# Convolution of a state-space layer: B and C of four sequences in one bank, and the turned tokens copied by ScalarE

### What is the reference?

```python
zxbcdt = u @ W_in.T
z0 = zxbcdt[..., :D_INNER]                       # 256 columns
x0 = zxbcdt[..., D_INNER:2 * D_INNER]            # 256
xBC = zxbcdt[..., 3 * D_INNER:3 * D_INNER + D_XBC]   # 256 of x, 16 of B, 16 of C
xBC_c = conv_general_dilated(xBC_c, conv_w, padding=[(D_CONV - 1, 0)], feature_group_count=D_XBC)  # 4 taps a channel
xBC = _silu(transpose(xBC_c) + conv_b)
x, Bm, Cm = xBC[..., :D_INNER], xBC[..., D_INNER:D_INNER + D_STATE], xBC[..., D_INNER + D_STATE:]
...                                              # scan over time: h = dA*h + dt*x*B ; y = h.C + D*x
mlp_skip = _silu(z0) * x0
return concatenate([mlp_skip, y], axis=-1) @ W_out.T
```

### What was edited?

B and C get banks and taps apart from x. For four sequences, B is projected into the four quarters (32 rows each, 16 of them zero) of one bank, in the next iteration C into the same bank; ScalarE and VectorE then do the taps on 128 rows, and the silu writes straight to `b_all` and `c_all`. B of four sequences is turned by four transposes and copied at once to `b_tokens`, which the state sums now read. The turned tokens of x are copied by ScalarE in place of VectorE, two tiles (a full bank) at a time. VectorE's first product comes between the second and the third tap. The loops run over one iteration more. Of the old lines, most that were only renumbered are left out here.

```diff
-C0 = [("conv_w", 3 * TAPS), ("conv_b", 3), ("gamma", 2), ("beta", 2), ("b_gate", 2)]
+C0 = [("conv_w", 4 * TAPS), ("conv_b", 4), ("gamma", 2), ("beta", 2), ("b_gate", 2)]
...
 def skip_conv_phase(nc, core, w_zx, w_out, w_xbc, conv_w, conv_b):
...
-        summed = sb("summed", [P, 2, 3, SEQ])
+        summed = sb("summed", [P, 2, 2, SEQ])
+        summed_bc = sb("summed_bc", [P, SEQ])
...
-        b_act = sb("b_act", [NSTATE, SEQ])
...
+        ps_z, ps_x0, ps_out, ps_xbc, ps_bc, ps_turn = core.bank[0], core.bank[1], core.bank[2], core.bank[3:5], core.bank[5], core.bank[6:8]
+        def quad_due(n, lag):
+            m, j = divmod(n - lag, TILES)
+            return m if j == 0 and 0 <= m < BATCH // TILES else None
...
             @block.tensor
...
                 pe.wait_ge(core.late_in, 16)
                 def project_z(n, k):
...
                     wait(pe, s.silu_z_done, 2 * n + k)
...
+                    nc.tensor.matmul(ps_z[:, :], w_zx[:, 2 * k * P:(2 * k + 1) * P], core.xnT[:, n * SEQ:(n + 1) * SEQ],
+                                     start=True, stop=True).then_inc(s.z_mm, 1)
                 def project_x0(n, k):
...
                     wait(pe, s.skip_done, 2 * n + k)
...
+                    nc.tensor.matmul(ps_x0[:, :], w_zx[:, (2 * k + 1) * P:(2 * k + 2) * P], core.xnT[:, n * SEQ:(n + 1) * SEQ],
+                                     start=True, stop=True).then_inc(s.x0_mm, 1)
                 def project_conv(n, m):
...
+                    wait(pe, s.first_tap, 2 * (n - 1) + m + 1)
+                    wait(pe, s.taps_done, 6 * (n - 1) + 4 + m + 1)
+                    nc.tensor.matmul(ps_xbc[m][:, :], w_xbc[:, m * P:(m + 1) * P], core.xnT[:, n * SEQ:(n + 1) * SEQ],
+                                     start=True, stop=True).then_inc(s.xbc_mm, 1)
+                def project_bc(m, which):
+                    at = 2 * m + which
+                    if which == 0:
+                        wait(pe, s.b_kept, m)
+                    wait(pe, s.bc_taps, PAD * at)
+                    for j in range(TILES):
+                        n = m * TILES + j
+                        last = nc.tensor.matmul(ps_bc[QUAD * j:QUAD * (j + 1), :], w_xbc[:, 2 * P + QUAD * which:2 * P + QUAD * (which + 1)],
+                                                core.xnT[:, n * SEQ:(n + 1) * SEQ], start=True, stop=True, tile_position=(0, QUAD * j))
+                    last.then_inc(s.bc_mm, 1)
+                def turn_b(m):
+                    pe.wait_ge(s.bc_silu, 2 * m + 1)
+                    pe.wait_ge(s.bc_taps, PAD * (2 * m + 2))
+                    for c in range(TILES):
+                        last = nc.tensor.transpose(ps_bc[:, c * P:(c + 1) * P], core.b_all[:, m, c * P:(c + 1) * P], core.ident[:, :])
+                    last.then_inc(s.b_turned, 1)
                 def out(n):
                     pe.wait_ge(s.skip_done, 2 * n + 2)
...
                                                     skip_group_check=True)
                     last.then_inc(s.out_mm, 1)
...
+                def turn(n, half):
+                    pe.wait_ge(s.silu_done, 2 * n + 2)
+                    wait(pe, s.kept, 2 * (n - 1) + half + 1)
+                    for c in range(2):
                         for k in range(2):
...
-                        nc.tensor.transpose(ps_turn[c % 2][:, INNER:INNER + NSTATE], b_act[:, c * P:(c + 1) * P],
-                                            core.ident[0:NSTATE, 0:NSTATE]).then_inc(s.turned, 1)
...
+                            at = (2 * half + c) * P
+                            last = nc.tensor.transpose(ps_turn[half][:, c * INNER + k * P:c * INNER + (k + 1) * P],
+                                                       x_act[:, k, at:at + P], core.ident[:, :])
+                    last.then_inc(s.turned, 1)
+                for n in range(BATCH + 1):
+                    if n < BATCH:
+                        project_conv(n, 0)
+                        project_conv(n, 1)
+                        project_z(n, 0)
+                        project_x0(n, 0)
+                    for which in range(2):
+                        if (m := quad_due(n, which)) is not None:
+                            project_bc(m, which)
+                    if (m := quad_due(n, 2)) is not None:
+                        turn_b(m)
+                    if n:
                         out(n - 1)
...
+                    if n < BATCH:
+                        project_z(n, 1)
+                    if n:
+                        turn(n - 1, 0)
+                    if n < BATCH:
+                        project_x0(n, 1)
+                    if n:
+                        turn(n - 1, 1)
             @block.scalar
             def _(act):
+                def first_tap(n, m):
+                    act.wait_ge(s.xbc_mm, 2 * n + m + 1)
+                    wait(act, s.silu_done, 2 * (n - 2) + m + 1)
+                    nc.scalar.activation(summed[:, n % 2, m, :], ps_xbc[m][:, :], ACT.Identity, bias=conv_b[:, m:m + 1],
+                                         scale=conv_w[:, TAPS * m + PAD:TAPS * m + TAPS]).then_inc(s.first_tap, 1)
+                def first_tap_bc(m, which):
+                    at = 2 * m + which
+                    act.wait_ge(s.bc_mm, at + 1)
+                    wait(act, s.bc_silu, at)
+                    nc.scalar.activation(summed_bc[:, :], ps_bc[:, :], ACT.Identity, bias=conv_b[:, 2 + which:3 + which],
+                                         scale=conv_w[:, TAPS * (2 + which) + PAD:TAPS * (3 + which)]).then_inc(s.bc_first, 1)
+                def silu_bc(m, which):
+                    act.wait_ge(s.bc_taps, PAD * (2 * m + which + 1))
+                    to = core.c_all if which else core.b_all
+                    nc.scalar.activation(to[:, m, :], summed_bc[:, :], ACT.Silu).then_inc(s.bc_silu, 1)
+                def keep_b(m):
+                    act.wait_ge(s.b_turned, m + 1)
+                    nc.scalar.activation(core.b_tokens[:, m, :, :].rearrange("p c d -> p (c d)"), ps_bc[:, :], ACT.Copy).then_inc(s.b_kept, 1)
                 def silu_of_z(n, k):
                     act.wait_ge(s.z_mm, 2 * n + k + 1)
                     wait(act, s.skip_done, 2 * (n - 1) + k + 1)
                     nc.scalar.activation(silu_z[:, k, :], ps_z[:, :], ACT.Silu).then_inc(s.silu_z_done, 1)
...
+                def silus(n):
+                    wait(act, s.turned, 2 * n)
                     for m in range(2):
...
-                    nc.scalar.activation(b_act[:, :], summed[0:NSTATE, u, 2, :], ACT.Silu)
...
-                    nc.scalar.activation(core.b_all[rows, n // TILES, :], summed[0:NSTATE, u, 2, :], ACT.Silu)
-                    nc.scalar.activation(core.c_all[rows, n // TILES, :], summed[32:32 + NSTATE, u, 2, :],
...
+                        act.wait_ge(s.taps_done, 6 * n + 4 + m + 1)
+                        nc.scalar.activation(x_act[:, m, :], summed[:, n % 2, m, :], ACT.Silu).then_inc(s.silu_done, 1)
+                def keep(n, half):
+                    act.wait_ge(s.turned, 2 * n + half + 1)
+                    t = n * TILES + 2 * half
+                    nc.scalar.activation(core.x_tokens[:, t:t + 2, :].rearrange("p t d -> p (t d)"), ps_turn[half][:, :],
+                                         ACT.Copy).then_inc(s.kept, 1)
+                for n in range(BATCH + 1):
+                    if n < BATCH:
+                        first_tap(n, 0)
+                        first_tap(n, 1)
+                        silu_of_z(n, 0)
+                    if n:
+                        silus(n - 1)
+                    for which in range(2):
+                        if (m := quad_due(n, which + 1)) is not None:
+                            silu_bc(m, which)
+                        if (m := quad_due(n, which)) is not None:
+                            first_tap_bc(m, which)
+                    if n < BATCH:
+                        silu_of_z(n, 1)
+                    if (m := quad_due(n, 2)) is not None:
+                        keep_b(m)
+                    if n:
+                        keep(n - 1, 0)
+                        keep(n - 1, 1)
             @block.gpsimd
             def _(pool):
                 nc.clear_and_free_semaphores(core.front_sems)
-                nc.gpsimd.memset(core.x_tokens[:, :, INNER + NSTATE:], 0.0)
                 for t in range(NT):
...
+                    pool.wait_ge(s.kept, t // 2 + 1)
                     nc.gpsimd.tensor_tensor(core.x_end[:, t, :].rearrange("p (h d) -> p h d", h=HEADS),
...
+                                            core.x_tokens[:, t, :].rearrange("p (h d) -> p h d", h=HEADS),
                                             core.w_end[:, t, :].unsqueeze(2).to_broadcast([P, HEADS, HDIM]), ALU.mult)
             @block.vector
             def _(dve):
-                dve.sem_inc(s.kept, 2)
                 def multiply(n, k):
                     if k == 0:
                         wait(dve, s.out_mm, n)
...
                 def add(n):
```

(134 more changed lines are left out.)

2 lines of the change are left out of this document (removed).

### What did one profiled run look like?

The page is one execution under the profiler, slowest core; times in us unless marked ns, Lnnn a source line. Parts: engine busy times, 40 slices in busy tenths (PEclk is TensorE's granted clock), DMA queues, the critical chain, the costliest instruction groups (busy, mean ns, idle before and its releaser), DMA issues. The chain is left out here.

```text
span 790.8 us, 21406 instructions
## 1 busy us (share of the span) xinstructions
PE 666.9 (84%) x7915; PEld 504.5 (64%) x7915; DVE 529.0 (67%) x1516; ACT 439.9 (56%) x1284; POOL 335.3 (42%) x418
## 2 busy tenths in 40 slices
PE   1889999987889859999998678888875899939995
PEld 0448777772555537777777355666664588739995
DVE  2465565634888767688875579899995466425663
ACT  0362555543565546787854079999994444314442
POOL 1000100000212226467777477676781276634543
PEclk9999999997999975899999589999996799979998
DMA  7277756557000022222200000000002700028662
GB/s 234 54 167 147 134 130 129 109 150 202 0 1 0 2 72 80 66 70 67 70 14 1 0 15 21 18 21 17 21 20 95 229 24 31 34 74 255 173 172 59
DMA packets 50359, 62.84 MB, mean 79 GB/s; under 512 B 5566, under 2 KB 30400, under 8 KB 50128
## 3 DMA queue, kind: packets, MB, share of 16 engines
q1 hardware_dynamic: 46960, 55.10, 26.9%
q0 software_dynamic: 3296, 6.37, 2.4%
HBM read 49.50 MB, written 12.40 MB: 78 GB/s over the span
## 5 line engine op out<-in xcount | busy, mean ns | idle before, releaser
L1364 ACT ACTIVATE at_probs<-banks,at_least 128x96 f32<-128x96 f32 (+1 forms) x512 | 122.9, 393 | 21.7 <-DVE at_least L1402 11.3
L210 PEld LDWEIGHTS banks<-w,f_gated 128*128 128x128 f32 x576 | 73.0, 192 | 26.2 <-issue 23.6
L199 PE MATMUL banks<-xnT,w 128*128 128x512 f32 x144 | 77.3, 636 | 2.6 <-ACT f_gated L303 2.6
L210 PE MATMUL banks<-w,f_gated 128*128 128x128 f32 x576 | 73.2, 275 | 0.0
L303 ACT ACTIVATE f_hidden<-banks 128x512 f32<-128x512 f32 x64 | 37.9, 597 | 56.5 <-PE banks L199 56.2
L946 ACT ACTIVATE ss_decays<-ss_cum_spread,minus_cum 128x64 f32<-128x64 f32 x256 | 64.3, 341 | 7.6 <-DVE ss_weights L1000 7.5
L1411 DVE STREAM_TRANSPOSE at_probsT<-at_probs 128x768 f32<-128x768 f32 x64 | 62.0, 968 | 5.7 <-ACT at_probs L1364 5.7
L1285 PE MATMUL banks<-at_k_pairs,at_q_heads 64*128 64x192 f32 x512 | 57.6, 350 | 2.4 <-POOL at_k_pairs L1212 2.2
L699 DVE SCALAR_TENSOR_TENSOR sc_summed<-banks,c,sc_summed 128x509 f32<-128x509 f32 (+5 forms) x72 | 50.0, 741 | 12.4 <-ACT sc_summed L630 11.0
L1786 POOL DMA_INDIRECT out<-e_y,expert_x x39 | 38.1, 978 | 43.1 <-DVE e_y L1862 43.1
L662 POOL TENSOR_TENSOR late<-x_tokens,w_end 128x256 f32<-128x256 f32 x32 | 19.0, 615 | 79.7 <-DVE x_tokens L707 79.7
(11 more groups left out here) (240 smaller groups left out, 1602.3 us busy)
## 6 DMA issues: line engine op xcount, KB each, us to landing
late<-gates_by_expert SPq DMA_DIRECT2D x14, 1024.0 KB, 13.6
expert_up<-in_w_up SPq DMA_DIRECT2D x39, 258.0 KB, 2.6
ss_cum_spread<-cum_rows SPq DMA_DIRECT2D x64, 128.0 KB, 2.8
sorted_x<-zeros SPq DMA_DIRECT2D x1, 2574.0 KB, 15.8
sorted_rows<-zeros SPq DMA_DIRECT2D x1, 2496.0 KB, 22.1
expert_x<-sorted_x SPq DMA_DIRECT2D x9, 264.0 KB, 6.5
e_residual<-sorted_rows SPq DMA_DIRECT2D x9, 256.0 KB, 4.3
x<-in_x SPq DMA_DIRECT2D x8, 256.0 KB, 6.9
```

What stands on the lines that cost most here:

```text
L199: nc.tensor.matmul(ps_up[(n * UPS + m) % 4][:, :], w_up[:, m * P:(m + 1) * P], core.xnT[:, n * SEQ:(n + 1) * SEQ], start=True, stop=True). ...
L210: last = nc.tensor.matmul(ps_down[n % 2][:, c * P:(c + 1) * P], held[:, c * P:(c + 1) * P], w_down[:, m * P:(m + 1) * P], start=(m == 0 an ...
L1364: last = nc.scalar.activation(probs[:, z % PROBS, u, g * KEYS + lo:g * KEYS + hi], ps_score(z)[:, g // 2, u, g % 2, lo:hi], ACT.Exp, bias= ...
```

### How long did it take before?

| what | before |
|---|---|
| time, median of 3 runs | 798.26 us (796.89 to 799.31) |
| the profiled execution's own time | 792.71 us |
| its span | 790.8 us |
| mean granted TensorE clock | 0.925 |
| PE busy, share of the span | 666.9 us, 84% |
| DVE busy | 529.0 us, 67% |
| ACT busy | 439.9 us, 56% |
| POOL busy | 335.3 us, 42% |

### What happened to the run time?

Change in run time: -2.6%.

The kernel after takes 777.06 us (median of 4 runs, 771.49 to 781.62), against 797.58 us before in the same session: ratio 0.9738, 95% interval 0.9682 to 0.9795, about 20.5 us less (16.4 to 25.4 by the interval). Its profiled execution took 780.02 us, with a span of 778.1 us, a granted clock of 0.910, PE busy 663.1 us, DVE 507.6, ACT 435.0 and POOL 333.9.

The account below looks back on a forecast made before the run. VectorE was taken to bound the convolution stage, about 10.4 of 11.26 us a sequence, then TensorE at about 9.5. Seven times 1.75 us less, 12 us, plus about 3 in the tail make 15: 783 us (776 to 791).

Parts of the forecast that it names:

- 15 us off the convolution stage: Convolution stage: 12 us from seven shorter periods and about 3 us from the tail, all reaching the kernel's end.
- VectorE's load: Convolution stage before: VectorE's taps, copies, products and sum, about 10.4 us, set the 11.26 us of a sequence.
- the limit only after the change: Convolution stage after: TensorE becomes the limit, 8.9 us a sequence besides B and C, with VectorE nearer 7.5.
- it waits for the silus: Convolution stage before: TensorE loses time at the turning, waiting for the copies and three small silus of B and C.
- The forecast period: Convolution stage after: one sequence takes about 9.5 us, 1.75 us less than before, seven times.
- Its eight transposes: TensorE's turning in a sequence after: eight transposes take 1.8 us, a pair at most 0.44 us.
- The output product: TensorE in each sequence of the convolution stage: the output product takes 1.95 us.
- B and C by fours, 0.65 forecast: TensorE after: two rounds of about 0.9 us and four transposes once in four sequences, some 0.65 us a sequence.
- the quarters of a bank run side by side: TensorE's projections of B and C: quarters overlap; in turn they would cost 1.3 us a sequence, near 793 us.
- the first sequence stays: Start of the convolution stage: the first sequence, at a lower clock, gains nothing.
- The last sequence with the tail: End of the convolution stage: loses the small silus and one ordered copy in each pair, about 3 us.
- The way it could have ended slower: Convolution stage: single banks and fixed orders make a round trip of 12 us, kernel 804 us; slower given 0.04.

### Why was the prediction right, and where it was not?

**The time was right; what it called the limit was not.** The prediction was 783 us (776 to 791), 15 us off the convolution stage, and the kernel takes 777.06. That it lies in the range is in part luck: the stage (from the first projection of the convolution to the first chunk sum of the stage behind it) gave 25.3 us, 10 more than the 15 forecast, and 25.3 us off the 797.58 before would have been 772.3, below the range; in the profiled executions a longer next stage took some of it back. As the limit before, the prediction gave VectorE's load: 10.4 us of taps, copies and products in a period of 11.26 us a sequence (the busy times of the stage, 50.0, 13.8, 10.8 and 5.5 us over eight sequences, make 10.0). That step failed. With the copies alone moved to ScalarE, 13.8 us of VectorE's work in all, the period stayed at 11.26 us and the stage at 99.45 us against 99.9. A nearly full engine can still be off the round that sets the period: there it simply waited 1.42 and 1.55 us in each sequence, where it had waited 0.23 and 0.99. The period ran through TensorE and ScalarE: TensorE, which the forecast made the limit only after the change, already worked 10.2 of the 11.26 us and waited 1.06, for the last small silu. That it waits for the silus the prediction had right; for the copies, which it named beside them, TensorE did not wait in these rounds.

**The main cause is that B and C left the round of every sequence.** With B and C by fours alone (copies on VectorE, product behind the taps) the stage fell from 99.9 to 81.7 us, 18.2 of the 25.3 us that the whole change takes from it. With the copies on ScalarE and the first product moved forward, but B and C by single sequences, it fell to 96.2 us only, the period was still 11.26 us, and the time was that of before (ratio 1.0003, 0.9955 to 1.0052). The run with B and C by fours also kept the copies of two tiles at a time and the earlier place of the output product among TensorE's projections; that these two gave little is argued, not shown: before, TensorE waited in each round for the silu alone. The round before, in the timeline of the kernel before:

```profile
224.31 0.44 PE L597 MATMUL banks<-consts,sc_x_act 128*128 128x128 f32 x2 [1.06 <-ACT c_all L642]
224.68 0.23 PE L598 MATMUL banks<-consts,sc_b_act 16*128 16x16 f32 x1
...
227.34 1.98 PE L579 MATMUL banks<-xnT,w 128*128 128x512 f32 x4
...
231.93 0.78 ACT L630 ACTIVATE sc_summed<-banks,c 48x512 f32<-48x512 f32 x1 [1.12 <-PE banks L579]
...
234.91 0.63 ACT L642 ACTIVATE c_all<-sc_summed 16x512 f32<-16x512 f32 x1
...
238.62 1.98 PE L579 MATMUL banks<-xnT,w 128*128 128x512 f32 x4
```

From the first projection (227.34) to ScalarE's first tap of B and C (231.93) are 4.6 us; from there to the end of the last small silu (235.54) 3.6 us; the turning, with one projection between its halves, takes the 3.05 us to the next first projection (238.62): 11.3 us together. No step of it waits for VectorE.

**Where the period went.** A plain sequence after takes 7.81 us (206.50 to 214.31), 3.45 less than 11.26. By the starts in the two timelines: the projections, one of them less, 1.05; the wait for the last small silu, 1.06; the turning of a sequence from 2.07 to 0.86 us, 1.21; the output product, the rest of about 0.13. So two thirds of it are TensorE's own work, and one third is its wait. The turning fell since a pair of 128-row transposes and one of 16 rows took 0.53 us a tile (224.31 to 224.84), while four of 128 rows take 0.43 us (212.58 to 213.01). B and C by fours cost 1.20, 1.20 and 0.53 us once in four sequences, so the mean of the second to seventh sequence is 8.59 us ((240.67 - 189.15) / 6). The split is read from timelines; no run took its parts one by one.

**Terms that were mis-sized.** The forecast period was 9.5 us, the measured mean is 8.59. Its eight transposes were 1.8 us, priced by a row that showed two of them as 0.44 us. That length holds more than the time until the next step can start: four are listed with 0.60 us (212.58), and the next projection starts 0.43 us behind their start. By starts eight take 0.86 us. The output product was put at 1.95 us by its length and takes 1.79 by starts (209.93 to 211.72). The projections, 0.86 us each, and B and C by fours, 0.65 forecast and 0.73 measured, were right. That the quarters of a bank run side by side, on which 1.3 us a sequence hung in the forecast, held: four of 512 columns in 1.00 us, where one projection takes 0.86. The Trainium skill (TensorE: Matmul & The Clock Gate, Part 3) has narrow matmuls in distinct column groups run at the same time; the trace agrees.

**That the first sequence stays was wrong.** It fell from 12.57 to 8.11 us. The lower clock that the prediction gave as the reason was there (0.78 granted from 180 to 190 us before), but a wait stood beside it: before, TensorE waited 3.17 us there for VectorE's first product, which stood behind nine taps; moving that product alone, on the old kernel, took the first sequence to 8.35 us. The last sequence with the tail gained 4.1 us (19.04 to 14.93), where 3 were forecast.

**The way it could have ended slower was real.** The prediction named a round trip that overlaps badly, 12 us a sequence and 804 us. The whole change has none, but its reordering alone, on the old kernel, has: VectorE's product waits 2.35 us for the output product behind six projections, VectorE's copies come late and hold up the turning, a sequence takes 14.1 us in the mean (13.3 with TensorE nearly all at full clock), the stage grows to 117.6 us and the kernel to 823.05 us. The harm came through those copies: on the old kernel with the copies on ScalarE the product waits the same 2.35 us, and the reordering takes the stage from 99.45 to 96.2 us. In the kernel after, the same place of the product is worth 4.65 us: the stage takes 79.2 us without it.

**Why 25.3 us of stage show as 20.5.** The next stage, from its first sum to its last y, took 132.6 us in the profiled execution before and 144.3 after, and 140 to 147 us in the six others, three of which had B and C by single sequences, as before. Windows of TensorE alone, before:

```profile
280.00:290.00 10.00, 5.57 (x116) 0.83 0.34 102
290.00:300.00 10.00, 7.81 (x94) 0.51 0.26 85
...
320.00:330.00 10.00, 9.41 (x138) 0.95 0.15 51
```

And after:

```profile
260.00:270.00 10.00, 4.29 (x71) 0.66 0.25 81
...
310.00:320.00 10.00, 10.00 (x66) 0.50 0.18 51
320.00:330.00 10.00, 10.00 (x124) 0.76 0.08 29
```

TensorE stood at half clock (1.2 of 2.4 GHz) for about 30 us before and about 60 us after, and fell to it behind a pause in both. Four runs of the kernel after alone span 771.5 to 781.6 us with clocks of 0.922 to 0.906, and seventeen later ones of the kernel before 791.7 to 803.0 us with clocks of 0.932 to 0.915. With nine unread projections put into the pauses of the kernel after the clock still fell in the execution profiled, once they were over, though 1.9 us of idle time were left among them. So the short stage of the execution profiled before was more likely chance than a cost of the change, as far as one profile of each kernel can say; 25.3 us also lies just within the interval of the measured gain (16.4 to 25.4 us). What sends the clock down in that stage stays open.

### What carries over to other kernels?

An engine that is busy for 90% of a period is not thereby the limit (here VectorE, with 10.0 of 11.26 us): follow one period from start to start, and see which wait closes it. Small pieces of work that every round repeats on three engines (here 16 and 48 rows of 128) are worth gathering until they fill the partitions, above all when the round waits for the last of them. Order and load have to be changed together: a product moved forward alone waited for the output product on another engine, held up the copies behind it and made the kernel 2.5% slower (1.6 to 3.3%); with the copies on another engine the same move did no harm, and in the new arrangement it gained 4.65 us of the stage.

### What was not expected of the hardware?

A 16-row transpose between pairs of 128-row ones made a tile take 0.53 us, where a pair alone takes about 0.22 (half of 0.43); the difference holds the work of the 16-row transpose too. The Trainium skill (TensorEngine Tiling (Array Packing), Tiling Modes) says that changing the tiling mode drains TensorE; the trace agrees in direction, as it does around the column quarters: they take 1.00 us, and the period grows by 1.20 us (9.01 against 7.81). No run isolates that price.

TensorE stayed at half clock for some 60 us while its records show it busy in every window (10.00 of 10 us from 270 to 320 us after). That stage is made largely of small products (64x32 and 16x256 among them); no run shows whether that is the cause.
